# Decoder stack on one core: score tables built a stage earlier, and the second cross attention stepped two heads at a time

## The chip, the cores and the metric

The kernel runs on one core of one Trainium2 chip. The metric is the device time of one execution in microseconds (us); smaller is better. The engines are PE (TensorE, matmul), DVE (VectorE), ACT (ScalarE), POOL (GpSimd) and SP, which issues DMAs; each runs its own instruction stream in order, and they meet at semaphores.

## The reference, cut to what matters

Eight sequences of 256 tokens with 128 features pass through two decoder layers. Each layer is an attention, a cross attention against a context and a feed forward part. The part that the change touches is the second layer's cross attention (16 heads of 8 features, all 256 keys, a distance penalty) and the feed forward part ahead of it:

```
def _L1_xattn_ref(query, key, value, wq, bq, wk, bk, wv, bv, wo, bo, time_decay):
    ...
    scores = jnp.einsum('bhqd,bhkd->bhqk', Q, K) / jnp.sqrt(jnp.float32(Dk))
    pos = jnp.arange(S, dtype=jnp.float32)
    decay = -time_decay * jnp.abs(pos[:, None] - pos[None, :])
    scores = scores + decay[None, None, :, :]
    attn = jax.nn.softmax(scores, axis=-1)
    ctx = jnp.einsum('bhqk,bhkd->bhqd', attn, V)
    ...
```

The first layer's cross attention has the same form with a causal mask in place of the distance penalty.

## The kernel before, in words

The program is a chain of phases, each one or two blocks of five engine streams, with a barrier between blocks: linear attention, feed forward 0, causal cross attention (`cross_causal`), memory read, causal attention, feed forward 1, cross attention 1 (`cross`, with `causal` false), experts.

**First block of a cross attention (projections).** Four groups g = 0..3 of 512 tokens. PE projects keys (L1349) and values (L1351) of the context, turns the normalised tokens (L1358), picks them into stacks of four heads, 32 rows to a head (L1337, eight stacks to a group, two matmuls each), and projects the queries (L1367). DVE normalises two groups ahead (`normed`, L246) and moves stacks from PSUM to the tensors QS and KS (L1254), as ACT does (L1298). In cross attention 1, POOL also clears the score tables KX, MX and EX (L1167), and DVE fills their decay rows in `block_tables` in the middle of group 1 (L1187 to L1230, 52 small instructions). After the last stack PE issues 16 filler matmuls (L257), turns KX and EX by 12 transposes (L1379, L1384), and ACT copies them to SEL and EQ (L1320, L1324). In `cross_causal` the lines are L805, L807, L814, L793, L823, L713 and L761; POOL builds SEL there (L689) and the first four masked key blocks (L674).

**Second block of cross attention 1 (the heads).** There are 128 heads (8 sequences of 16). Each head is scored twice. The first time, as a "lead", PE scores queries against keys (L1450, `score_q`), adds the far part of the penalty (L1458, `off_blocks`) and the near part (L1472, `bias`, four matmuls over 32 columns of the array each), and DVE takes the row maxima (L1600). POOL packs the 16 maxima of a sequence (L1667, L1672), PE turns them (L1509, `maxima`), ACT copies them to MT. The second time PE scores keys against queries (L1430, `score`), subtracts the maxima and adds the far part (L1441, `less_max`), adds `bias`, and ACT takes the exponentials (L1687). Every fourth head is followed by `values` (L1522) in two halves t = 0 and 1; once a sequence ACT copies the collected output (L1693, `outputs`), and PE and DVE finish it (`tail1` L1535, `tail2` L1542, `tail3` L1548). L1430, L1441, L1450 and L1458 use 32 rows of the array each, rows 32*(h%4).

The lead runs 23 heads ahead. Leads take PSUM banks 0 to 2 in turn, heads take banks 3 to 5, so a lead a may start when the maximum of a-3 has been taken (`begin_ahead`), and a head may start when the exponential of three slots before is done (`begin`):

```
def begin(h):
    wait(pe, "exp", slot(h) - 2)
def begin_ahead(a):
    wait(pe, "max", a - 2)
```

One step of the loop has one head n: it scores n+1, subtracts the maxima of n, scores the lead n+23, adds the far part of the lead n+22, and ends with the biases of n (signals S to ACT) and of n+22 (signals A to DVE). `keep_busy` (L1558) are filler matmuls between the leads that run before the first head.

Of the kernel before, what the change touches and what calls it, by code (L numbers as in the profile page):

```python
# [6 lines left out]
ALU = mybir.AluOpType  # L7
# [7 lines left out]
P = 128  # L15
# [53 lines left out]
def build(nc, x, ctxT, wts, cols, rows, wup, wdown, cwd, out):  # L69
    with ExitStack() as ctx:  # L70
# [408 lines left out]
        def feed_forward(cx, L, func, eps, stats):  # L479
            cut, at = arena(cx, SCRATCH)  # L480
# [11 lines left out]
            with nc.Block() as block:  # L492
                @block.vector
                def _(dve):
# [10 lines left out]
                    for g in range(NG):  # L505
# [103 lines left out]
        LEAD = 23  # L609
# [3 lines left out]
        def cross_causal(cx, stats):  # L613
# [64 lines left out]
            with nc.Block() as block:  # L678
                @block.gpsimd
                def _(pool):  # L680
# [6 lines left out]
                                       pattern=[[1, P]], channel_multiplier=-1).then_inc(n_("table"), 1)  # L687
                    pool.wait_ge(n_("rows_of"), 1)
# [416 lines left out]
        def cross(cx, L, stats):  # L1105
# [19 lines left out]
            cut, at = arena(cx, 8300)  # L1125
            MASK = cut(P, BF16)
            MX = cut(2 * NV * P)
            MX5 = MX.rearrange("p (v t i r) -> p v t i r", v=NV, t=2, i=4)
            M = [cut(NBLK * H).rearrange("p (t h) -> p t h", t=NBLK) for _ in range(2)]
            DEC = cut(P)  # L1130
            gap = cut(P)
            start_of_rest = at[0]
            KX = cut(4 * KT * P)
            KX5 = KX.rearrange("p (g t i r) -> p g t i r", g=4, t=KT, i=4)
            EX = cut(2 * NV * P)
            EX5 = EX.rearrange("p (v t i r) -> p v t i r", v=NV, t=2, i=4)
            gapi = cut(P).bitcast(I32)
            posi = cut(2).bitcast(I32)
            pos = cut(2)
            dec = cut(4)  # L1140
            below = cut(5)
            inside = cut(4)
            side = cut(12).rearrange("p (s r) -> p s r", s=3)
            lhs = cut(2 * 16).rearrange("p (t r x) -> p t r x", t=2, r=4)
            rhs = cut(4 * 16).rearrange("p (v t r x) -> p v t r x", v=2, t=2, r=4)
# [14 lines left out]
            with nc.Block() as block:  # L1160
                @block.gpsimd
                def _(pool):
                    zero, table = n_("zeroed"), n_("table")
                    values_cleared(pool, range(2), n_("ones"))
                    pool.wait_ge(n_("hn"), 2)
                    for t_ in (KX, MX, EX):
                        pool.memset(t_, 0.0).then_inc(zero, 1)  # L1167
                    pool.memset(below, 1.0).then_inc(zero, 1)
                    if causal:
                        pool.memset(MASK, 0.0).then_inc(zero, 1)  # L1170
                    else:
                        pool.iota(gapi, pattern=[[-1, P]], base=0, channel_multiplier=1).then_inc(n_("iota"), 1)
                        pool.iota(posi, pattern=[[P, 2]], base=0, channel_multiplier=1).then_inc(n_("iota"), 1)
                    pool.wait_ge(zero, 5 if causal else 4)
                    for g in range(4):
                        pool.memset(KX5[:, g, :, :, 2 * g:2 * g + 2], -1.0).then_inc(table, 1)
                    pool.affine_select(out=below, in_=below, compare_op=ALU.is_ge, fill=0.0, base=-1,
                                       pattern=[[32, 5]], channel_multiplier=-1).then_inc(table, 1)
                    if causal:
                        pool.affine_select(out=MASK, in_=MASK, compare_op=ALU.is_ge, fill=-BIG, base=0,  # L1180
                                           pattern=[[1, P]], channel_multiplier=-1).then_inc(table, 1)

                def block_tables(dve):

                    s = n_("d")
                    dve.wait_ge(n_("table"), 5)
                    dve.tensor_tensor(inside, below[:, 1:5], below[:, 0:4], ALU.subtract).then_inc(s, 1)  # L1187
                    decay_rows(dve, s)

                def decay_rows(dve, s):  # L1190

                    dve.wait_ge(sem("rows_loaded"), 16)
                    dve.tensor_scalar(dec[:, 0:1], row("decay"), 1.0, None, ALU.mult).then_inc(s, 1)
                    dve.tensor_tensor(side[:, 0, :], below[:, 0:4], below[:, 1:5], ALU.add).then_inc(s, 1)
                    dve.wait_ge(n_("iota"), 2)
                    dve.tensor_copy(gap, gapi).then_inc(s, 1)
                    dve.tensor_copy(pos, posi).then_inc(s, 1)
                    dve.wait_ge(s, 5)
                    dve.tensor_copy(dec[:, 1:2].bitcast(F32R), dec[:, 0:1]).then_inc(s, 1)
                    dve.tensor_scalar(side[:, 0, :], side[:, 0, :], -1.0, None, ALU.add).then_inc(s, 1)  # L1200
                    dve.tensor_scalar(side[:, 1, :], below[:, 0:4], 0.0, 1.0, ALU.mult, ALU.add).then_inc(s, 1)
                    dve.tensor_scalar(side[:, 2, :], below[:, 0:4], 0.0, -1.0, ALU.mult, ALU.add).then_inc(s, 1)
                    dve.scalar_tensor_tensor(out=gap, in0=gap, scalar=-1.0, in1=gap, op0=ALU.mult,
                                             op1=ALU.max).then_inc(s, 1)
                    dve.wait_ge(s, 10)
                    dve.tensor_tensor(dec[:, 2:3], dec[:, 0:1], dec[:, 1:2], ALU.subtract).then_inc(s, 1)
                    dve.wait_ge(s, 11)
                    dve.tensor_scalar(DEC, ident[:, :], dec[:, 0:1], -1.0, ALU.mult, ALU.mult).then_inc(s, 1)
                    for t in range(2):
                        for x in range(2):  # L1210
                            dve.tensor_scalar(lhs[:, t, :, x], inside, pos[:, t:t + 1], -1.0, ALU.mult, ALU.mult)\
                                .then_inc(s, 1)
                            dve.tensor_scalar(lhs[:, t, :, 2 + x], inside, dec[:, 1 + x:2 + x], None, ALU.mult)\
                                .then_inc(s, 1)
                        for v in range(2):
                            of = side[:, (0, 1, 2)[v - t], :]
                            for x in range(2):
                                dve.tensor_scalar(rhs[:, v, t, :, x], of, dec[:, 1 + x:2 + x], None, ALU.mult)\
                                    .then_inc(s, 1)
# [1317 lines left out]
```

## Time and profile before

| | us |
|---|---|
| median of 3 runs | 974.64 |
| lowest, highest | 972.62, 975.93 |
| the profiled execution, its own time | 974.84 |
| its span in the trace | 973.1 |
| PE busy | 889.3 (91%) |
| DVE, ACT, POOL busy | 526.0, 405.5, 185.1 |

The span is what the trace shows between the first and the last instruction; the execution's own time is 1.74 us longer. Matmuls are pipelined and their records overlap, so PE's busy share says where PE is at work, not how fast; the distance between the starts of records says how fast.

### The profile page before, as it was taken

The page shows a single profiled execution, that of the slowest core. Times are in us where ns is not written, and L with a number is a line of the kernel's source. Part 1 is how long each engine was busy: PE and PEld are TensorE (multiplying, and loading weights), DVE is VectorE, ACT ScalarE, POOL GpSimd, SP SyncE. Part 2 cuts the span into 40 slices and gives each one's busy share as a digit, 9 for nine tenths or more (in the row PEclk, how much of TensorE's full clock was granted, in tenths as well). Part 3 has the DMA queues.
Part 4 walks back from the last instruction along what each step waited for, and adds up shares of the span by engine and source line. Part 5 has one row for each costly group of instructions (what it writes and reads, how often), then busy time and mean ns, then how long its engine had stood idle before and what let it go on. Part 6 is the DMA issues. An engine that isn't in the chain of part 4 may idle for free. (4 is left out here: it accounts for less than half of the span.)

```text
span 973.1 us, 18340 instructions
## 1 busy us (share of the span) xinstructions
PE 889.3 (91%) x7230; PEld 536.0 (55%) x7230; DVE 526.0 (54%) x1384; ACT 405.5 (42%) x741; POOL 185.1 (19%) x325
## 2 busy tenths in 40 slices
PE   3789789999998889999968999999989999999996
PEld 2547456777774555554645556555554444444442
DVE  4562756555523977995373665666235133443354
ACT  2343344555556643123344065555544633333310
POOL 4305516444303103641110100100000000000000
PEclk9999899999999999998998999999999999999999
DMA  5000100000000000000000000000031687676777
GB/s 193 1 1 1 44 0 2 2 1 1 2 1 1 1 1 0 1 1 0 21 24 1 1 4 3 3 3 4 2 114 67 135 184 163 145 167 141 163 171 175
DMA packets 12677, 47.27 MB, mean 49 GB/s; under 512 B 1840, under 2 KB 3888, under 8 KB 8496
## 3 DMA queue, kind: packets, MB, share of 16 engines
q1 hardware_dynamic: 12592, 46.10, 19.4%
q8 instruction: 58, 0.95, 0.4%
q14 instruction: 27, 0.22, 0.1%
HBM read 44.52 MB, written 1.57 MB: 47 GB/s over the span
## 5 line engine op out<-in xcount | busy, mean ns | idle before, releaser
L2421 PE MATMUL PS<-AR 128*128 128x512 f32 x256 | 126.6, 594 | 4.8 <-DVE AR L2330 4.8
L2391 PE MATMUL PS<-AR 128*128 128x512 f32 x256 | 126.2, 593 | 0.0
L1600 DVE TENSOR_REDUCE AR<-PS 128x2 f32<-128x512 f32 x128 | 88.5, 691 | 65.5 <-PE PS L1472 63.8
L1687 ACT ACTIVATE AR<-PS 128x512 f32<-128x512 f32 x128 | 76.4, 597 | 66.6 <-PE PS L1472 66.4
L1078 ACT ACTIVATE AR<-PS 128x384 f32<-128x384 f32 x128 | 62.7, 491 | 58.7 <-PE PS L886 58.7
L2330 DVE TENSOR_TENSOR AR<-AR,VA 128x512 f32<-128x512 f32 x64 | 43.8, 691 | 79.0 <-PE PS L2421 47.9
L2421 PEld LDWEIGHTS PS<-AR 128*128 128x128 f32 x256 | 48.3, 190 | 67.4 <-issue 57.2
L2391 PEld LDWEIGHTS PS<-AR 128*128 128x128 f32 x256 | 48.3, 190 | 58.7 <-issue 57.8
L674 POOL TENSOR_TENSOR RING<-KS,AR 128x1024 fp32r<-128x1024 f32 x32 | 60.6, 1897 | 54.1 <-PE PS L886 27.7
L990 DVE TENSOR_REDUCE AR<-PS 128x2 f32<-128x512 f32 x64 | 43.6, 688 | 45.8 <-PE PS L866 42.6
L1430 PE MATMUL PS<-QS,KS 32*128 32x256 f32 x256 | 63.5, 327 | 2.9 <-ACT AR L1687 1.6
L257 PE MATMUL PS<-identb 128*128 128x512 bf16 x222 | 56.0, 393 | 9.0 <-PEq L90 9.0
L1450 PE MATMUL PS<-KS,QS 32*128 32x256 f32 x256 | 63.8, 328 | 0.0
L1458 PE MATMUL PS<-EQ,SEL 32*128 32x256 f32 x256 | 63.7, 328 | 0.0
L1441 PE MATMUL PS<-MT,SEL 32*128 32x256 f32 x256 | 63.7, 328 | 0.0
L2350 ACT ACTIVATE VA<-PS 128x512 f32<-128x512 f32 x64 | 38.0, 597 | 56.3 <-PE PS L2391 56.2
L1472 PE MATMUL PS<-AR 128*32 128x64 f32 x2048 | 59.9, 226 | 0.0
L1430 PEld LDWEIGHTS PS<-QS,KS 32*128 32x128 f32 x256 | 37.5, 183 | 37.5 <-issue 23.4
L880 PE MATMUL PS<-MT,SEL 128*128 128x384 f32 x128 | 56.6, 442 | 0.6 <-ACT MT L1073 0.6
L1472 PEld LDWEIGHTS PS<-AR 128*32 128x32 f32 x2048 | 35.5, 109 | 20.4
L2122 POOL TENSOR_TENSOR AR<-AR 128x1152 f32<-128x1152 f32 x16 | 34.7, 2172 | 39.9 <-DVE AR L2108 25.5
L1522 PE MATMUL PS<-AR,VA 128*32 128x256 f32 x512 | 39.3, 380 | 1.8 <-ACT AR L1693 1.8
(350 smaller groups left out, 1814.7 us busy)
## 6 DMA issues: line engine op xcount, KB each, us to landing
AR<-gates SPq DMA_DIRECT2D x64, 512.0 KB, 6.5
AR<-in_ctxT SPq DMA_DIRECT2D x8, 256.0 KB, 3.1
AR<-in_wup SPq DMA_DIRECT2D x8, 256.0 KB, 4.9
AR<-in_wdown SPq DMA_DIRECT2D x8, 256.0 KB, 6.1
W<-in_wts SPq DMA_DIRECT2D x2, 768.0 KB, 9.0
X<-in_x SPq DMA_DIRECT2D x4, 256.0 KB, 3.9
out_x<-AR SPq DMA_DIRECT2D x4, 256.0 KB, 2.1
RO<-in_rows SPq DMA_DIRECT2D x1, 738.0 KB, 6.4
```

Source lines behind the costliest of these rows:

```text
L674: pool.tensor_tensor(held(n).rearrange("p (i k) -> p i k", i=4), over(KS[:, c:c + S].bitcast(F32), 4, 1), over(BAND, S, 2), ALU.mult)\
L880: pe.matmul(to[:, 0:NCOL], SEL[:, (h % H) * P:(h % H + 1) * P], MT[:, m:m + NCOL], start=True, stop=True, skip_group_check=True)
L1078: act.activation(PT[:, h % 8, 0:NCOL], PS[:, 3 + slot(h) % 3, 0:NCOL], ACT.Exp)\
L1430: pe.matmul(PS[:, 3 + slot(h) % 3, t * S:t * S + S - q0], KS[r:r + 32, bass.ds(stack_col(b, g) + t * P, P)], QS[r:r + 32, bass.ds(stack_co ...
L1441: pe.matmul(PS[:, 3 + slot(h) % 3, t * S:t * S + S - q0], SEL[r:r + 32, k * P:(k + 1) * P], MT[r:r + 32, m0 + q0:m0 + S], start=False, sto ...
L1450: pe.matmul(PS[:, a % 3, c0:c0 + KEYS[t]], QS[r:r + 32, bass.ds(stack_col(b, g) + t * P, P)], KS[r:r + 32, bass.ds(stack_col(b, g), KEYS[t])],
L1458: pe.matmul(PS[:, a % 3, S * t:S * t + S], SEL[r:r + 32, t * P:(t + 1) * P], EQ[r:r + 32, S * t:S * t + S], start=False, stop=True, skip_g ...
L1472: last = pe.matmul(to, DEC[:, c_], over(gap[:, c_], 2), start=False, stop=True, skip_group_check=True)
L1600: dve.tensor_reduce(M[b % 2][:, :, pos_], PS[:, a % 3, 0:NCOL].rearrange("p (x c) -> p x c", x=NBLK), AX_X, ALU.max).then_inc(n_("max"), 1)
L1687: act.activation(PT[:, h % 8, 0:NCOL], PS[:, 3 + slot(h) % 3, 0:NCOL], ACT.Exp)\
L2391: pe.matmul(to, WU[:, k * P:(k + 1) * P], chunk(HT, c), start=True, stop=True)\
L2421: pe.matmul(acc(c), WD[:, k * P:(k + 1) * P], hw[n % 3], start=False, stop=True, skip_group_check=True).then_inc(m_("down"), 1)
```

## The change

1. The tables (KX, MX, EX, the decay row DEC and the distances `gap`) of cross attention 1 move into a tensor TAB that also lives during feed forward 1. POOL clears and fills them there (`tables_filled`), ahead of its clearing of the value tensor; DVE fills the decay rows there in three parts, after the row statistics of groups 0, 1 and 2 (`decay_begun`, `decay_factors`, `decay_placed`).
2. In cross attention 1 the 12 transposes stand at the start of the projections, followed by 8 filler matmuls (14 before); ACT copies SEL and EQ right after the statistics; the first stack waits for these copies. The 16 fillers, the transposes and the copies at the block's end are gone.
3. In `cross_causal` POOL waits until DVE has normalised all four groups before it builds SEL and the masked keys.
4. The head loop of cross attention 1 has 64 steps of two heads n, n+1 and two leads n+22, n+23. `values` follows every step, a half each; `tail1`, `tail2`, `tail3` and `maxima` stand after or ahead of even steps m = 6, 10, 14 and 14.

```
-        LEAD = 23
+        LEAD = 22
...
                     pool.affine_select(out=MASK, in_=MASK, compare_op=ALU.is_ge, fill=-BIG, base=0,
                                        pattern=[[1, P]], channel_multiplier=-1).then_inc(n_("table"), 1)
+                    pool.wait_ge(n_("hn"), NG)
                     pool.wait_ge(n_("rows_of"), 1)
...
                             dve.bn_stats(ST[:, 6 * k:6 * k + 6], X[:, k * D:(k + 1) * D]).then_inc(n_("stats"), 1)
+                        if tab and g < 3:
+                            (decay_begun, decay_factors, decay_placed)[g](dve, tab, n_)
...
+                    if tab:
+                        tables_filled(pool, tab, n_)
                     values_cleared(pool, range(2, B), sem(f"v{L}_filled"))
...
-                        if g == 1 and not causal:
-                            block_tables(dve)
...
-                    warm(pe, bank(1, 0), 14)
+                    if not causal:
+                        selections()
+                    warm(pe, bank(1, 3), 14 if causal else 8)
...
-                    pe.wait_ge(n_("table"), 5)
-                    if not causal:
-                        warm(pe, bank(0, 0), 16)
-                        pe.wait_ge(n_("decay_rows"), 16)
...
+                    def step(heads, leads):
+
+                        if heads and heads[0] % H == 0:
+                            pe.wait_ge(n_("exp"), max_slot(heads[0] // H) + 1)
+                        for t in range(2):
+                            for k in range(2):
+                                if heads:
+                                    if t == 0:
+                                        begin(heads[k])
+                                    score(heads[k], t)
+                                if leads:
+                                    if t == 0:
+                                        begin_ahead(leads[k])
+                                    score_q(leads[k], t)
+                            for k in range(2):
+                                if heads:
+                                    less_max(heads[k], t)
+                                if leads and not causal:
+                                    off_blocks(leads[k], t)
+                        for h in heads:
+                            bias(3 + slot(h) % 3, True).then_inc(n_("S"), 1)
+                        for a in leads:
+                            bias(a % 3, False).then_inc(n_("A"), 1)
...
-                        step(at_most(n + 1), n, at_most(n + LEAD), at_most(n + LEAD - 1) if n else None)
-                        if n >= 5 and n % 4 == 1:
-                            values((n - 5) // 4, 0)
-                        if n >= 6 and n % 4 == 2:
-                            values((n - 6) // 4, 1)
+                        step([n, n + 1], [n + LEAD, n + LEAD + 1] if n + LEAD < NH else [])
+                        if n >= 4:
+                            values(n // 4 - 1, n % 4 // 2)
```

The steps of the loop on PE, first before: one step of one head, with `values` behind it. Names in brackets are the semaphores waited on, under the name each was first given in the program: in this listing y0_aT is ACT's exponentials and y0_t1 is DVE's maxima.

```order
L1430 MATMUL PS<-QS1,KS1 128x256 [waits y0_t1,y0_aT]
L1441 MATMUL PS<-MT1,SEL1 128x256
L1450 MATMUL PS<-KS1,QS1 128x256
L1458 MATMUL PS<-EQ1,SEL1 128x256
L1430 MATMUL PS<-QS1,KS1 128x256
L1441 MATMUL PS<-MT1,SEL1 128x256
L1450 MATMUL PS<-KS1,QS1 128x256
L1458 MATMUL PS<-EQ1,SEL1 128x256
L1472 MATMUL PS<-AR7 32x2x32 x8
L1522 MATMUL PS<-AR7,VA 32x256 [waits y0_aT]
L1522 MATMUL PS<-AR7,VA 32x256 x3
```

The same place after the change, the first 12 rows of one step of two heads; here y0_pv is the exponentials and y0_turned the maxima, and L1460, L1480, L1471 and L1488 are the former L1430, L1450, L1441 and L1458.

```order
L1460 MATMUL PS<-QS1,KS1 128x256 [waits y0_pv]
L1480 MATMUL PS<-KS1,QS1 128x256 [waits y0_turned]
L1460 MATMUL PS<-QS1,KS1 128x256 [waits y0_pv]
L1480 MATMUL PS<-KS1,QS1 128x256 [waits y0_turned]
L1471 MATMUL PS<-MT1,SEL1 128x256
L1488 MATMUL PS<-EQ1,SEL1 128x256
L1471 MATMUL PS<-MT1,SEL1 128x256
L1488 MATMUL PS<-EQ1,SEL1 128x256
L1460 MATMUL PS<-QS1,KS1 128x256
L1480 MATMUL PS<-KS1,QS1 128x256
L1460 MATMUL PS<-QS1,KS1 128x256
L1480 MATMUL PS<-KS1,QS1 128x256
```

Four more far parts and 16 bias matmuls follow, of the two heads first and of the two leads last. There was one wait point at the head of a step; now there are four, one at each of the first four matmuls.

The end of the projections of cross attention 1 on PE before: the last stack, the fillers, the transposes and the barrier.

```order
L1337 MATMUL PS<-parts_1,PICK 128x512
L257 MATMUL PS<-identb 128x512 [waits a0_mv]
L257 MATMUL PS<-identb 128x512 x15
L1379 MATMUL PS<-ident,AR 128x128 [waits a0_proj,a0_att,a0_hT]
L1379 MATMUL PS<-ident,AR 128x128 x7
L1384 MATMUL PS<-ident,AR 128x128 x4
L1160 UNCONDITIONAL_BRANCH
```

The start of the same block after the change (L1373 and L1378 are the transposes, L1391 is the first projection).

```order
L1351 UNCONDITIONAL_BRANCH [waits barrier_Pool_Activation_PE_DVE_SP_release]
L1373 MATMUL PS<-ident,TAB 128x128 [waits w4_loaded]
L1373 MATMUL PS<-ident,TAB 128x128 x7
L1378 MATMUL PS<-ident,TAB 128x128 x4
L257 MATMUL PS<-identb 128x512 x8
L1391 MATMUL PS<-AR,W 128x512 [waits a0_attT]
```

The transposes moved from the end of the block to its start, and the wait for DVE's table rows went with them into the barrier ahead of the block.

## Rows read from the trace of the kernel before

**Rows 1.** Stretches: us, then busy time of each engine, granted clock, DMA

```profile
107.53:121.22 13.69, 9.39 (x33) 6.54 (x32) 9.89 (x16) 4.85 (x8) 6.33 (x4) 0.75 0.07 20
121.22:140.13 18.91, 16.20 (x73) 11.29 (x72) 10.67 (x21) 11.25 (x19) 0.00 (x1) 1.00 0.00 0
492.38:500.42 8.04, 6.98 (x34) 5.02 (x32) 5.20 (x13) 4.75 (x8) 0.00 (x0) 1.00 0.10 33
500.42:533.51 33.09, 23.88 (x101) 15.82 (x100) 16.81 (x73) 12.94 (x22) 0.00 (x0) 0.85 0.00 0
536.20:560.27 24.07, 23.98 (x306) 13.37 (x306) 15.27 (x23) 0.72 (x2) 3.68 (x10) 1.00 0.01 1
560.27:687.90 127.63, 121.78 (x3019) 75.64 (x3019) 78.94 (x136) 70.75 (x124) 8.69 (x48) 1.00 0.01 3
687.90:712.32 24.42, 23.39 (x375) 13.56 (x371) 2.95 (x11) 14.64 (x27) 1.44 (x8) 1.00 0.01 2
```

**Rows 2.** Timeline, DVE in cross attention 1: start, us, engine, line

```profile
502.01 0.15 DVE L1187 TENSOR_TENSOR AR<-AR 128x4 f32<-128x4 f32 x1
...
508.06 0.49 DVE L1230 COPY AR<-AR 128x64 f32<-128x64 f32 x4
```

**Rows 3.** Timeline, end of feed forward 1 (DVE) and first block behind it (ACT)

```profile
480.86 0.69 DVE L511 TENSOR_TENSOR X<-PS,AR 128x512 f32<-128x512 f32 x1 [1.98 <-PE PS L581]
...
487.93 0.69 ACT L1304 ACTIVATE parts<-PS,CO 128x512 fp32r<-128x512 f32 x1 [2.34 <-PE PS L1349]
```

**Rows 4.** Timeline, normalising a group beside POOL and with POOL idle

```profile
109.34 3.74 POOL L674 TENSOR_TENSOR RING<-KS,AR 128x1024 fp32r<-128x1024 f32 x2 [1.07 <-DVE KS L713]
...
111.24 4.29 DVE L246 TENSOR_SCALAR AR<-X,MV,RS 128x128 f32<-128x128 f32 x4
...
495.79 1.11 DVE L246 TENSOR_SCALAR AR<-X,MV,RS 128x128 f32<-128x128 f32 x4
```

**Rows 5.** Timeline of four steps of the head loop, PE, DVE and ACT

```profile
565.90 0.38 PE L1430 MATMUL PS<-QS,KS 32*128 32x256 f32 x1
...
566.34 0.43 PE L1472 MATMUL PS<-AR 128*32 128x64 f32 x16
566.58 0.61 PE L1522 MATMUL PS<-AR,VA 128*32 128x256 f32 x8
566.72 0.60 ACT L1687 ACTIVATE AR<-PS 128x512 f32<-128x512 f32 x1 [0.63 <-PE PS L1472]
566.83 0.69 DVE L1600 TENSOR_REDUCE AR<-PS 128x2 f32<-128x512 f32 x1 [0.54 <-PE PS L1472]
567.13 0.38 PE L1430 MATMUL PS<-QS,KS 32*128 32x256 f32 x1
...
567.93 0.38 PE L1430 MATMUL PS<-QS,KS 32*128 32x256 f32 x1
...
568.07 1.49 DVE L1600 TENSOR_REDUCE AR<-PS 128x2 f32<-128x512 f32 x2 [0.54 <-PE PS L1472]
...
568.91 0.35 PE L1430 MATMUL PS<-QS,KS 32*128 32x256 f32 x1
...
570.14 0.38 PE L1430 MATMUL PS<-QS,KS 32*128 32x256 f32 x1
```

**Rows 6.** Groups of instructions: busy us, mean ns, idle before them, releaser

```profile
L1600 DVE TENSOR_REDUCE AR<-PS 128x2 f32<-128x512 f32 x128 | 88.5, 691 | 65.5 <-PE PS L1472 63.8
```

**Rows 7.** Timeline, PE before the first head: biases of a lead, next lead

```profile
540.39 0.32 PE L1472 MATMUL PS<-AR 128*32 128x64 f32 x8
...
540.96 0.38 PE L1450 MATMUL PS<-KS,QS 32*128 32x256 f32 x1
```

**Rows 8.** Timeline, once-a-sequence work: `tail1`, the copy of `outputs`, `values` behind it

```profile
606.68 0.66 PE L1535 MATMUL PS<-ident,AR 128*128 128x128 f32 x4
607.27 0.38 PE L1430 MATMUL PS<-QS,KS 32*128 32x256 f32 x1
...
622.40 0.59 ACT L1693 ACTIVATE AR<-PS 128x512 f32<-128x512 f32 x1
...
623.13 0.64 PE L1522 MATMUL PS<-AR,VA 128*32 128x256 f32 x8 [0.21 <-ACT AR L1693]
```

More of the change, by code:

```diff
@@ new lines, in tables_filled @@
+        def tables_filled(pool, tab, n_):
+            zero, table = n_("zeroed"), n_("table")
+            for name in ("KX", "MX", "EX"):
+                pool.memset(tab[name], 0.0).then_inc(zero, 1)
+            pool.memset(tab["below"], 1.0).then_inc(zero, 1)
+            pool.iota(tab["gapi"], pattern=[[-1, P]], base=0, channel_multiplier=1).then_inc(n_("iota"), 1)
+            pool.iota(tab["posi"], pattern=[[P, 2]], base=0, channel_multiplier=1).then_inc(n_("iota"), 1)
+            pool.wait_ge(zero, 4)
+            for g in range(4):
+                pool.memset(tab["KX5"][:, g, :, :, 2 * g:2 * g + 2], -1.0).then_inc(table, 1)
+            pool.affine_select(out=tab["below"], in_=tab["below"], compare_op=ALU.is_ge, fill=0.0, base=-1,
+                               pattern=[[32, 5]], channel_multiplier=-1).then_inc(table, 1)
@@ L1102, in _, with cross @@
                     turned(B - 1)
[L1105 removed]
+        def cross(cx, L, stats, tab=None):
             causal = L == 0
@@ L1305, in high, with selections @@
                                        bias=(bq, col(f"bk{L}"))[k], scale=1.0).then_inc(n_("high"), 1)
+                    def selections():
+                        act.wait_ge(n_("selp"), KT)
+                        for x in range(KT):
+                            act.activation(SEL[:, x * 4 * P:(x + 1) * 4 * P], bank(1, x), ACT.Copy)\
+                                .then_inc(n_("sel"), 1)
+                        if not causal:
+                            act.wait_ge(n_("eqp"), 1)
+                            act.activation(EQ[:, :], bank(1, 2)[:, 0:NV * S], ACT.Copy).then_inc(n_("sel"), 1)
                     norm_stats_act(act, f"x{L}")
+                    if not causal:
+                        selections()
                     act.wait_ge(n_("bq"), 2)
@@ L1317, in _ @@
                     evict(range(8 * NG - 4, 8 * NG))
-                    act.wait_ge(n_("selp"), KT)
-                    for x in range(KT):
-                        act.activation(SEL[:, x * 4 * P:(x + 1) * 4 * P], bank(0, 1 + x), ACT.Copy)\
-                            .then_inc(n_("sel"), 1)
-                    if not causal:
-                        act.wait_ge(n_("eqp"), 1)
-                        act.activation(EQ[:, :], bank(0, 3)[:, 0:NV * S], ACT.Copy).then_inc(n_("sel"), 1)
+                    if causal:
+                        selections()
                 @block.tensor
@@ L1332, in stacks @@
                                 pe.wait_ge(n_("low"), 2 * g + (2, 1)[k])
+                            if j == 0 and not causal:
+                                pe.wait_ge(n_("sel"), KT + 1)
                             if j >= 4:
@@ L2452, in build, with from_tab @@
         phase(causal_attention, "m_stats")
-        phase(feed_forward, 1, ACT.Gelu_apprx_tanh, 1e-6, "a1_stats")
-        phase(cross, 1, "f1_stats")
+        with ExitStack() as held:
+            TAB = held.enter_context(nc.sbuf_tensor("TAB", [P, 2560], F32))
+            used = [0]
+            def from_tab(n):
+                used[0] += n
+                return TAB[:, used[0] - n:used[0]]
+            tab = score_tables(from_tab, KTILE, KTILE)
+            phase(feed_forward, 1, ACT.Gelu_apprx_tanh, 1e-6, "a1_stats", tab)
+            phase(cross, 1, "f1_stats", tab)
         with ExitStack() as cx:
```

233 lines of the change are left out of this document (107 added, 126 removed).

## The prediction, as written before the run

> **What bounds the kernel now.** I read the stretches first: they give each part's length, its busy time by engine and its granted clock [rows 1]. The head loop of cross attention 1 is the longest piece that the change rewrites: 24.07 us before the first head, 127.63 us for heads 0 to 105, which have leads beside them, 24.42 us for the last 22 heads. PE is busy in 121.78 of the 127.63 us, while DVE waits 65.5 us for PE ahead of its maxima [rows 6]. So PE's own work paces the loop, and DVE and ACT have room. The projections are different: in 107.53 to 121.22 and in 500.42 to 533.51 PE is busy 9.39 of 13.69 and 23.88 of 33.09 us, at a granted clock of 0.75 and 0.85 where their undisturbed sisters have 1.00. There DVE is what PE waits for.
>
> Then I read the timeline of single steps, for starts and not for durations, as matmul records overlap [rows 5]. The step at 565.90 has its first bias at 566.34: two rounds of four matmuls, .22 us a round. `values` starts .24 after the first bias, the next step .55 after `values`. So such a step takes 1.23, and one without `values` (567.13 to 567.93) .80. ACT starts .38 after the first bias (8 records of L1472 signal S), DVE .49 after it (8 more records signal A): 8 bias records cost .11, and a signal takes about .28 from its last record's issue. The last step waits: it starts .98 behind its predecessor, not .80, and .15 after the first of two maxima ends (568.07 plus .69 is 568.76, start 568.91). I take .15 as the way from DVE's or ACT's end to PE. Four heads take 4.24 us (565.90 to 570.14).
>
> **Tables built a stage earlier.** DVE's 52 table instructions fill 502.01 to 508.55 in the middle of the projections [rows 2], and PE stands behind them, first idle, then at the lower clock. Without them the last two groups should look like those of the causal cross attention, whose block does the same work and has no tables there: 18.91 us from the third group's first projection to the next block, against 33.09 [rows 1]. That one difference takes in the 6.5 us of DVE work, the clock, the 16 fillers, the 12 transposes and ACT's copies at the end: **-14.2**. Both blocks end on the same evictions.
>
> Where the work goes: DVE's last part, 16 copies (four took .49 with overlap, .41 apart), needs 1.7 us and goes into 1.98 us of idle ahead of 480.86 [rows 3], some .2 us to spare; the other two parts (1.5 and 3.3 us) have the longer gaps ahead of the earlier groups. If the cover were gone, the cost is the 1.7 us at most. POOL's clearing moves in front of its value clearing in feed forward 1, where POOL has nothing else and nobody waits until the barrier: nothing. In front of cross attention 1, 12 transposes (four take .59 [rows 8], so 1.8 us) replace 6 fillers of 512 columns (6 x 512 columns at 2.4 GHz, 1.3 us); ACT's three copies, .6 each, fit in the 2.34 us it idled ahead of 487.93 [rows 3]. I take 0, at most +.5.
>
> **POOL held back in the causal projections.** Normalising a group took DVE 4.29 us beside POOL's L674 and 1.11 us in cross attention 1, POOL idle [rows 4]. With POOL held until the fourth group is normalised, the second group should take the 8.04 us of its sister, not 13.69 [rows 1]: **-5.65**. Held back behind POOL's wait are four masked blocks, 1.9 us each (3.74 for two [rows 4]), and SEL, which I take for as long: some 9.5 us from about 112, so ready near 122; the first user is PE behind 140. Hidden. Bounds: 0 if DVE meets POOL elsewhere, -5.65 otherwise; I take the whole, as the same DVE instruction is in both rows.
>
> **The head loop.** Counting PE's work alone, a step of two heads has four rounds (.88), then 32 bias records; `values` starts after .24 plus .22 = .46 and ends the step after .55: 1.89 us, against 2.12 for two heads now. But the banks did not change: three for leads, three for heads. The fourth matmul of a step, the second lead's, needs the maximum of the first lead of the step just before, whose bias is third of four. From the first bias B: A at 24 records reaches DVE at B+.60 (.49 plus .11), the maximum takes .69, the way to PE .15: the fourth matmul starts at B+1.44. PE would be there at B+1.01. Behind it in the same stream are all the subtractions, the far parts and the second round of scores, and its own 32 rows need four matmuls in a row: .86 until the next first bias. A step is thus 1.44 + .86 = **2.30 us**, not 1.89. The second head, waiting for the exponential, is earlier: .38 + .60 + .15 = B+1.13. 53 steps give 121.9.
>
> Added per sequence: the first half of `values` waits for ACT's copy of the last sequence's output, which ACT starts only behind the exponential of the step's first head: .38 + .60 + .59 + .15 = B+1.72 [rows 5, 8], next step at B+2.27, not B+1.44: .83. `tail1` takes PE .59 (606.68 to 607.27) [rows 8] and shows .15 beyond the slack, `tail3` as much by the same row, `tail2` nothing; with `maxima` ahead, the second head waits for both exponentials (B+.38+.60+.60+.15 = B+1.73): .3. Sum 1.43, six times: 8.6. Heads 0 to 105 then take 130.5, against 127.63: **+2.9**.
>
> The last 11 steps have no leads. The second head's exponential rules: 1.13 + .86 = 1.99, 21.9 in all, plus about 2.7 of the same extras: 24.6 against 24.42, **+.2**. Before the first head, A comes after 8 records (DVE at B+.38): .38 + .69 + .15 + .86 = 2.08 us for two leads, where one takes 1.00 now; the biases and the filler in between (.57 now [rows 7], .68 with 16 records) fit. Eleven steps come to some 22.4 with the last filler; the priming step goes (.84 of PE), but step 0 now starts behind ACT's copy of the maxima (.28 + .59 + .15). I take the 24.07 us as unchanged: **0**.
>
> **Two rules against the rows.** PE changes between 32-row matmuls and full-height ones once a step: .80 less two rounds (.44) and two times .11 leaves .14 for it [rows 5]. The Trainium skill ("TensorEngine Tiling (Array Packing)", Key Properties) says that changing the tiling mode drains TensorE. By that rule alone half of 128 changes go and the loop gains 64 times .14, 9 us. The Trainium skill ("TensorE: Matmul & The Clock Gate", The mechanism) also says that matmuls start and end strictly in order, which speaks against this change: one held matmul holds all behind it. The drain is in my sum of PE's work; the order decides whether it is seen.
>
> **Sum.** 974.84 - 14.2 - 5.65 + 2.9 + .2 = 958.1 us. The profiled execution stood .2 above the median of 974.64, so against the median the saving of 16.7 gives 957.9; I say 958. A measurement of this kernel tells about .3% (3 us) from no change.
>
> **The rivals.**
> - *The banks don't hold the loop; PE's work does* (1 in 10). Steps of 1.89 with the tails in full view: 53 x 1.89 = 100.2, plus per sequence 1.26 for the copy, .6 each for `tail1`, `tail3` and `maxima` and .4 for `tail2`, 3.5 x 6 = 21: 121. That is -6.4; the last heads -2, the leads -5. Time 941. It speaks for it that DVE is idle half the stretch [rows 6]; against it, that PE already waits for a maximum once in four heads, with the signal given farther ahead than it will be [rows 5]. The skill's rule on the drain leads here.
> - *The second hold-up stays* (1 in 10). SEL and the masked blocks, later on POOL, or another DVE instruction takes up the delay in the causal projections; the second group keeps its 13.69. Time 964.
> - *Slower than before: PE's clock falls in the loop* (1 in 20). Each step now leaves PE idle .43 us of 2.30. At 1.2 GHz instead of 2.4 a step grows by its .86 of rounds and some .3 of biases, to 3.5 us. From 14 of the 53 steps on the saving of 16.7 is gone (14 x 1.2); with 20 the time is 982. Against it: the clock fell in stretches where PE idled for microseconds on end (4.3 of 13.69), and here no pause is longer than half a microsecond.
> - *The table move doesn't do what it says*: a part collides in feed forward 1 and shifts the barrier, +2 to +6, 962 (1 in 20).
>
> **How the numbers follow.** My own case has 7 in 10. Its range: a step of 2.30 is a sum of four rows, each good to .03; between 2.2 and 2.4 the loop moves by 5 us each way, so 952 to 964. The range of 8 in 10 leaves out the two far rivals: 948 to 968. Faster by over .3%: .93 (all but the clock case and a corner of the rest); within: .02; slower: .05.
>
> **What would show it.** Stack groups 3 and 4 of cross attention 1 in about 19 us to the next block, the clock at 1.00; the causal second group in 8; DVE's normalising near 1.1. In the loop: PE idle ahead of the second L1480 of a step, released by DVE's maximum, about .4 us a time; steps 2.3 us apart; 1.99 apart at the end, released by ACT. I am wrong if steps stand 1.9 apart, if the hold stands elsewhere, or if the granted clock drops.

## The result and the profile after

The changed kernel takes 947.59 us (median of 4, 944.97 to 949.26) against 974.83 us: a ratio of 0.972, interval 0.969 to 0.975. It is faster, by 27.2 us where 16.7 were forecast, and the time lies .4 us below the lower end of the forecast's range, 948. The profiled execution has a span of 946.8 us, 26.3 less than before.

The stretches, cut at the same places as in [rows 1] (us; busy time and records of PE, PEld, DVE, ACT, POOL; granted clock; DMA):

```profile
107.46:115.51 8.05, 6.97 (x34) 5.01 (x32) 5.20 (x13) 4.74 (x8) 3.47 (x2) 1.00 0.10 35
495.62:514.54 18.92, 16.21 (x74) 11.30 (x72) 10.67 (x21) 11.26 (x19) 0.01 (x1) 1.00 0.00 0
517.22:543.46 26.24, 25.41 (x280) 16.55 (x280) 14.18 (x22) 0.63 (x2) 3.70 (x10) 0.58 0.01 1
543.46:663.90 120.44, 114.66 (x3031) 77.79 (x3031) 74.80 (x135) 66.04 (x124) 8.68 (x48) 0.96 0.02 4
663.90:686.25 22.35, 20.93 (x376) 13.31 (x373) 3.38 (x11) 13.92 (x27) 1.45 (x8) 1.00 0.01 2
```

| stretch | before | after | difference | forecast |
|---|---|---|---|---|
| causal projections, second group | 13.69 | 8.05 | -5.64 | -5.65 |
| cross attention 1, third group to next block | 33.09 | 18.92 | -14.17 | -14.2 |
| front of cross attention 1 (PE's first matmul to the first projection) | 3.30 | 3.81 | +.5 | 0 |
| leads, up to the loop | 24.07 | 26.24 | +2.2 | 0 |
| heads 0 to 105 | 127.63 | 120.44 | -7.2 | +2.9 |
| last 22 heads | 24.42 | 22.35 | -2.1 | +.2 |
| sum | | | -26.4 | -16.75 |

The sum explains the span. Everything ahead of the loop came as forecast; the loop did not, in two opposite ways.

**The held matmul.** A step and the start of the next in PE's, DVE's and ACT's timeline in the loop (line numbers of the changed kernel: L1460 `score`, L1480 `score_q`, L1471 `less_max`, L1488 `off_blocks`, L1502 `bias`, L1554 `values`, L1626 maxima, L1713 exponentials). Columns: start, duration, engine, line, operation, tiles, shapes, count, idle time before:

```profile
554.83 0.65 PE L1502 MATMUL PS<-TAB 128*32 128x64 f32 x32
555.22 1.08 ACT L1713 ACTIVATE AR<-PS 128x512 f32<-128x512 f32 x2 [0.93 <-PE PS L1502]
555.30 0.61 PE L1554 MATMUL PS<-AR,VA 128*32 128x256 f32 x8
555.44 1.29 DVE L1626 TENSOR_REDUCE AR<-PS 128x2 f32<-128x512 f32 x2 [0.73 <-PE PS L1502]
555.85 0.38 PE L1460 MATMUL PS<-QS,KS 32*128 32x256 f32 x1
555.85 0.38 PE L1480 MATMUL PS<-KS,QS 32*128 32x256 f32 x1
555.87 0.38 PE L1460 MATMUL PS<-QS,KS 32*128 32x256 f32 x1
556.19 0.38 PE L1480 MATMUL PS<-KS,QS 32*128 32x256 f32 x1
...
556.41 0.28 PE L1488 MATMUL PS<-EQ,SEL 32*128 32x256 f32 x1
...
556.53 0.27 PE L1480 MATMUL PS<-KS,QS 32*128 32x256 f32 x1
556.65 0.27 PE L1488 MATMUL PS<-EQ,SEL 32*128 32x256 f32 x1
556.85 0.65 PE L1502 MATMUL PS<-TAB 128*32 128x64 f32 x32
```

Read it against [rows 5]. The first bias B is at 554.83; DVE starts at B+.61 (forecast B+.60). Three of the four scores of the next step start at 555.85, where PE gets to them; the fourth, the second lead's, starts at 556.19, B+1.36, .06 after the first of the two maxima ends (one takes .69: 555.44 + .69 = 556.13). That is the hold that was forecast. But it was forecast at B+1.44, and from there to the next bias it takes .66, not .86: the rounds start .22, .12 and .12 apart and the bias .20 behind the last. The step is 2.02, not 2.30.

**The copy of the output.** Once a sequence `values` waits for ACT's copy of the output, as in [rows 8] but longer:

```profile
567.26 0.65 PE L1502 MATMUL PS<-TAB 128*32 128x64 f32 x32
568.88 0.64 PE L1554 MATMUL PS<-AR,VA 128*32 128x256 f32 x8 [0.96 <-ACT AR L1719]
570.12 0.65 PE L1502 MATMUL PS<-TAB 128*32 128x64 f32 x32
```

L1719 is the copy, issued behind the fifth exponential. That step takes 2.86, with .96 us of idle, seven times.

**The lead phase.** The clock of this stretch is granted at 0.58, that is mostly at 1.2 GHz and not 2.4; in [rows 1] it was 1.00. The fall is seen in the distance of the biases:

```profile
517.89 0.43 PE L1502 MATMUL PS<-TAB 128*32 128x64 f32 x16
519.68 0.43 PE L1502 MATMUL PS<-TAB 128*32 128x64 f32 x16
521.48 0.65 PE L1502 MATMUL PS<-TAB 128*32 128x64 f32 x16
523.88 0.65 PE L1502 MATMUL PS<-TAB 128*32 128x64 f32 x16
```

1.80 us apart, then 2.40, with the same 16 records at .65 and not .43; it stays so through the first head steps, of which two take 2.83 and the third 2.53. Before it fell, PE had pauses of under half a microsecond in every step of 1.80, with one filler matmul for two leads; PE's records cover 3.11 of the 3.18 us from the start of the phase to 520.40. In [rows 7] a lead is a step of its own and has its own filler.

**The rest.** In feed forward 1 the last table part (L561, L566) lies where it was forecast, against [rows 3], with .35 us to spare:

```profile
473.12 0.48 DVE L561 COPY TAB<-TAB 128x64 f32<-128x64 f32 x4
...
474.34 0.49 DVE L566 COPY TAB<-TAB 128x64 f32<-128x64 f32 x4
475.18 0.69 DVE L602 TENSOR_TENSOR X<-PS,AR 128x512 f32<-128x512 f32 x1 [0.35 <-PE PS L676]
```

In the causal projections DVE's normalising is the 1.1 us of its sister in [rows 4], and POOL's SEL starts right behind it:

```profile
110.87 1.10 DVE L246 TENSOR_SCALAR AR<-X,MV,RS 128x128 f32<-128x128 f32 x4
```

```profile
112.04 1.89 POOL L785 CAST SEL<-AR 128x2048 fp32r<-128x2048 f32 x1 [7.86 <-DVE AR L246]
113.90 7.45 POOL L769 TENSOR_TENSOR RING<-KS,AR 128x1024 fp32r<-128x1024 f32 x4
```

DVE's maxima, [rows 6], wait less for PE, and `values` are the only matmuls of the loop with a sizeable wait of their own (groups of the page: busy, mean ns, idle before):

```profile
L1626 DVE TENSOR_REDUCE AR<-PS 128x2 f32<-128x512 f32 x128 | 82.9, 687 | 60.5 <-PE PS L1502 60.4
...
L1480 PE MATMUL PS<-KS,QS 32*128 32x256 f32 x256 | 55.2, 357 | 0.1
...
L1554 PE MATMUL PS<-AR,VA 128*32 128x256 f32 x512 | 39.8, 384 | 7.0 <-ACT AR L1719 7.0
```

The hold itself is hardly in such a list: L1480 shows .1 us of idle, because the records of the three matmuls ahead of it overlap the pause. The list of weight loads (PEld) of L1480 puts only 1.2 us down to DVE's maxima. The size of the hold is read from the starts.

### The profile page after: what moved, and what is told of

It is laid out like the page before. It is cut to its first block and busy times, and to the rows that moved or that the text cites. A ratio compares the mean times of both kernels' runs of the same rounds, so it can differ in the third digit from the quotient of the medians.

```text
span 946.8 us, 18180 instructions
## 1 busy us (share of the span) xinstructions
PE 873.3 (92%) x7196; PEld 536.3 (57%) x7196; DVE 517.2 (55%) x1384; ACT 399.5 (42%) x741; POOL 184.8 (20%) x325
## 5 line engine op out<-in xcount | busy, mean ns | idle before, releaser
L1626 DVE TENSOR_REDUCE AR<-PS 128x2 f32<-128x512 f32 x128 | 82.9, 687 | 60.5 <-PE PS L1502 60.4
L1713 ACT ACTIVATE AR<-PS 128x512 f32<-128x512 f32 x128 | 71.1, 596 | 62.5 <-PE PS L1502 62.5
L1086 DVE TENSOR_REDUCE AR<-PS 128x2 f32<-128x512 f32 x64 | 43.6, 688 | 45.8 <-PE PS L962 42.6
L769 POOL TENSOR_TENSOR RING<-KS,AR 128x1024 fp32r<-128x1024 f32 x32 | 60.4, 1893 | 40.8 <-PE PS L982 27.7
L257 PE MATMUL PS<-identb 128*128 128x512 bf16 x200 | 52.8, 404 | 7.9 <-PEq L90 7.9
L1480 PE MATMUL PS<-KS,QS 32*128 32x256 f32 x256 | 55.2, 357 | 0.1
L1502 PE MATMUL PS<-TAB 128*32 128x64 f32 x2048 | 47.4, 233 | 0.0
L1554 PE MATMUL PS<-AR,VA 128*32 128x256 f32 x512 | 39.8, 384 | 7.0 <-ACT AR L1719 7.0
L1460 PE MATMUL PS<-QS,KS 32*128 32x256 f32 x256 | 45.0, 336 | 0.7 <-ACT MT L1706 0.7
L1488 PE MATMUL PS<-EQ,SEL 32*128 32x256 f32 x256 | 44.4, 311 | 0.0
L1502 PEld LDWEIGHTS PS<-TAB 128*32 128x32 f32 x2048 | 34.4, 116 | 11.0 <-issue 2.5
L1480 PEld LDWEIGHTS PS<-KS,QS 32*128 32x128 f32 x256 | 35.7, 204 | 8.4 <-issue 4.4
L1460 PEld LDWEIGHTS PS<-QS,KS 32*128 32x128 f32 x256 | 27.7, 188 | 20.6 <-ACT AR L1713 14.3
```

The source lines that it names most:

```text
L257: pe.matmul(to, identb[:, :], over(identb[:, :], 4), start=True, stop=True, skip_group_check=True)
L769: pool.tensor_tensor(held(n).rearrange("p (i k) -> p i k", i=4), over(KS[:, c:c + S].bitcast(F32), 4, 1), over(BAND, S, 2), ALU.mult)\
L1460: pe.matmul(PS[:, 3 + slot(h) % 3, t * S:t * S + S - q0], KS[r:r + 32, bass.ds(stack_col(b, g) + t * P, P)], QS[r:r + 32, bass.ds(stack_co ...
L1480: pe.matmul(PS[:, a % 3, c0:c0 + KEYS[t]], QS[r:r + 32, bass.ds(stack_col(b, g) + t * P, P)], KS[r:r + 32, bass.ds(stack_col(b, g), KEYS[t])],
L1488: pe.matmul(PS[:, a % 3, S * t:S * t + S], SEL[r:r + 32, t * P:(t + 1) * P], EQ[r:r + 32, S * t:S * t + S], start=False, stop=True, skip_g ...
L1502: last = pe.matmul(to, DEC[:, c_], over(gap[:, c_], 2), start=False, stop=True, skip_group_check=True)
```

## The experiments

Times are medians of four; the kernel before ran beside each group of them at 976.4, 976.0 and 975.6. All start from the changed kernel unless said otherwise. The changed kernel itself did not run beside them: a difference from its 947.59 is good to 1 or 2 us, as the kernel before reads .8 to 1.6 us higher there, and a smaller part of it is read from the traces.

**1. The loop of before with the new tables.**

```
-                    for n in range(0, NH, 2):
-                        step([n, n + 1], [n + LEAD, n + LEAD + 1] if n + LEAD < NH else [])
+                    for n in range(NH):
+                        step(at_most(n + 1), n, at_most(n + LEAD), at_most(n + LEAD - 1) if n else None)
```

> The changed kernel with the head loop of before (one head per step, lead of 23); the tables and the hold-back of POOL stay changed. Theory read from the two traces: leads, heads 0 to 105 and the last heads went from 176.1 to 169.0 us, so this kernel takes 7.1 us more than the changed one, 954.7. Rival, the forecast as it stood (the new loop costs 3.1 us and the tables gave more than 19.85): this kernel is faster than the changed one, about 944.5.

Measured: 954.49 (952.3 to 954.86), ratio 0.976, interval 0.971 to 0.982. The new loop is worth 7 us, where the forecast had it cost 3. The lead phase here, one filler to one lead, ran at a clock of 1.00:

```profile
514.88:538.95 24.07, 23.97 (x307) 13.36 (x306) 15.28 (x23) 0.72 (x2) 3.69 (x10) 1.00 0.01 1
```

**2. The order of a step's biases.**

```
-                        for h in heads:
-                            bias(3 + slot(h) % 3, True).then_inc(n_("S"), 1)
-                        for a in leads:
-                            bias(a % 3, False).then_inc(n_("A"), 1)
+                        for k in range(2):
+                            if leads:
+                                bias(leads[k] % 3, False).then_inc(n_("A"), 1)
+                            if heads:
+                                bias(3 + slot(heads[k]) % 3, True).then_inc(n_("S"), 1)
```

> Only the order of the four biases of a step changes: first lead, first head, second lead, second head. Theory (three lead banks hold the fourth matmul): the first lead's signal comes after 8 bias records and not 24, .23 us earlier, so the fourth matmul starts 1.13 us behind the first bias, not 1.36, and a step takes 1.79 instead of 2.02; some 45 steps of 53 are unheld otherwise, so 937.5 us. Rival (PE's own work sets the step, the order of the same 32 records is nothing): 947.6, steps of 2.02 stay.

Measured: 943.34 (941.32 to 944.12), ratio 0.966, interval 0.960 to 0.972. That interval reaches the changed kernel's 0.972, so the trace has to decide. A plain step takes 1.82 us: the ring of three lead banks holds the step, since the same 32 records in another order shorten it by .20. The total gain, 4.3 us, is less than half of the 10 expected. Only three steps of the eight in a sequence are plain. In others the hold is covered: with `tail1` a step takes 2.28 before and 2.27 after the edit, with `tail2` 2.09 and 2.06, with `tail3` 2.33 both times, so there PE's own work decides; the steps with the copy wait and with `maxima`, where exponentials come .1 later now, grow by .11 each. A sequence of eight steps takes 17.68 us, not 18.10.

**3. ACT's copy one exponential earlier.**

```
-                        exponentials(n)
                         if b and m == 4:
                             outputs(b - 1)
+                        exponentials(n)
```

> ScalarE copies the finished output of a sequence ahead of the exponential of the fifth head of the next, not behind it. Theory: PE's wait of .96 us for that copy, once in seven of the eight sequences, goes and the exponentials have room, 1.1 us of step time each: 7 x 1.1 = 7.7, 940 us. Rival (the copy now delays that exponential by .6, and its bank holds the second head of the next step): gains half at most, 944 or no change.

Measured: 940.32 (939.59 to 941.46), 7.3 us less. The wait of `values` for L1719 is gone, and the step that had it takes 2.02 us, not 2.86; the copy lies in time in which ACT waited:

```profile
565.73 0.61 ACT L1719 ACTIVATE AR<-PS 128x512 f32<-128x512 f32 x1
566.78 1.08 ACT L1713 ACTIVATE AR<-PS 128x512 f32<-128x512 f32 x2 [0.45 <-PE PS L1502]
```

**4. Two fillers per step of the lead phase.**

```
                         step([], [a, a + 1])
-                        keep_busy(1)
+                        keep_busy(2)
```

> Two fillers of 512 columns per step of the lead phase instead of one, as many per lead as before the change. Theory (the granted clock fell to its lower level there because of the idle time between the steps): the clock stays up, the 11 steps take 1.80 us each (26.2 down to about 21.5 us in all) and the first head steps 2.02 instead of 2.83, so 940.5 us. Rival (the fall has another reason, such as the idle ahead of the block): the clock falls as before and the fillers show, 11 x .2 to .4, so 948 to 952.

Measured: 940.55 (937.13 to 946.48), 7.0 us less. The lead phase and the start of the loop run at the upper level, with all steps 1.80 apart (the first row is the stretch that took 26.24):

```profile
516.16:536.91 20.75, 20.07 (x292) 12.39 (x292) 14.19 (x22) 0.64 (x2) 3.70 (x10) 1.00 0.01 2
536.91:560.00 23.09, 21.78 (x604) 14.84 (x604) 14.18 (x22) 14.20 (x25) 1.45 (x8) 1.00 0.02 4
```

Six profiles have one filler for two leads (the changed kernel, experiments 2, 3, 6, 7 and 8), and in each the clock fell in the lead phase; four have two fillers (experiments 4, 5, 9 and 10), and in none did it fall there. The 1.05 us of idle ahead of the phase, in which PE starts the new block, stands in the profile of experiment 5 too, so it alone is not the cause. The spread of the times is wide: in the slowest of the four, the profiled one, the clock fell in the last heads instead:

```profile
670.00:680.00 10.00, 10.00 (x108) 5.99 (x106) 0.85 (x3) 3.83 (x8) 0.00 (x0) 0.50 0.00 0
```

**5. All three together.** Edits 2, 3 and 4 in one kernel.

> The changed kernel with all three edits tried before: biases in the order first lead, first head, second lead, second head; the copy of the output ahead of the fifth exponential; two fillers per step of the lead phase. Theory (they act at different places): a sequence of the loop takes 5 plain steps of 1.82 less one, 4 x 1.82 + 2.27 + 2.06 + 2.58 + 2.33 = 16.5 us instead of 18.1, the last copy wait gives 1.1 more, the lead phase and the low clock 7: 947.6 - 10.4 - 1.1 - 7 = 929 us. Rival (removing one hold uncovers another, the exponentials): 934 to 937.

Measured: 925.90 (923.95 to 928.31), ratio 0.947, interval 0.942 to 0.952. The gains add up to 929, and some 3 us more lie ahead of the loop: 2.1 of them arise at the end of causal attention 1, where the clock varies from one execution to the next (a mean of .66 over 10 us in the profile of the changed kernel, .83 in this one). Experiment 10, the same kernel, doesn't have them.

**6. POOL not held back in the causal projections.**

```
-                    pool.wait_ge(n_("hn"), NG)
                     pool.wait_ge(n_("rows_of"), 1)
```

> The changed kernel without the new wait of POOL in the causal projections. Theory (that wait is worth the 5.65 us by which the second group got shorter): 953.2 us, the group back at 13.7. Rival (POOL's later start costs something elsewhere that would now come back, or the barrier absorbs it): under 951.

Measured: 954.71 (950.96 to 959.26), 7.1 us more. DVE's normalising is at 4.3 us again, with POOL at work on the masked keys (L769) beside it, and PE waits for DVE behind it; the second group takes 13.95 us. The total is no finer a measure than the spread allows: in the profiled one of the four the clock also fell in the last heads.

```profile
107.09 5.60 POOL L769 TENSOR_TENSOR RING<-KS,AR 128x1024 fp32r<-128x1024 f32 x3 [1.07 <-DVE KS L808]
108.99 4.30 DVE L246 TENSOR_SCALAR AR<-X,MV,RS 128x128 f32<-128x128 f32 x4
114.03 3.75 PE L888 MATMUL PS<-RING,PICK 128*128 128x512 f32 x8 [4.25 <-DVE QS L808]
```

**7. The tables back in cross attention 1.** The kernel before with the new loop and the new wait of POOL. The lines show how it differs from the changed kernel.

```
-                        if tab and g < 3:
-                            (decay_begun, decay_factors, decay_placed)[g](dve, tab, n_)
...
+                        if g == 1 and not causal:
+                            block_tables(dve)
```

> The kernel before with the new head loop and the new wait of POOL, but with the tables built inside cross attention 1 as before. Theory (the move is worth 14.18 us in the last two projection groups and costs .5 at the front): 947.6 + 13.7 = 961.3 us. Rival (the lower clock of the lead phase hangs on what stands ahead of it, the lead phase then takes its time otherwise): 2 to 5 us away from that.

Measured: 959.85 (956.92 to 969.73), 12.3 us more, with a spread as large as the difference; the stretch itself is the better measure, third group to next block:

```profile
493.10:525.13 32.03, 22.76 (x102) 15.50 (x100) 16.84 (x73) 12.94 (x22) 0.01 (x1) 0.89 0.00 1
```

That stretch is 13.1 longer than with the tables moved, 1.1 less than in [rows 1], whose clock was .85. The price of the tables there depends on how long the clock stays down.

**8. A round of four more.** In each step the first group of scores is emitted twice, the same values written again.

```
                         for t in range(2):
-                            for k in range(2):
+                            for k in (0, 1, 0, 1)[:4 if t == 0 else 2]:
```

> In each step the first group of scores (one matmul per head and lead) is emitted twice, the same values written again: one round of four more per step, next to another round and not to a change of matmul height. Theory (such an inner round costs .12 us; the .20 to .22 of the first and last belong to the change between 32-row and full-height matmuls): 75 steps x .12 plus 1 for those at the low clock, 957.6 us. Rival (a round costs .22 as forecast): 964 or more. Third way (PE has room while it waits for the maximum): no change, which the order of the stream speaks against.

Measured: 955.38 (950.94 to 961.87), 7.8 us more. The total is a poor measure, as the spread is 11 us, and in the profiled execution, the fastest of the four, the clock was down for some 17 us from the lead phase on against 31 in the changed kernel. In the trace the held step is 2.14 and the unheld lead step 1.92, both .12 more: an inner round costs .12. It also shows that a held PE has no room for work that stands behind the held matmul: it comes on top.

**9. A bias between the rounds.** From the kernel of experiment 5, eight of a step's 32 bias records move between its two halves: the same work, with one more change from 32-row to full-height matmuls and back. The signal S of that head moves to its last `less_max`, in lines not shown here.

```
+                            if heads and t == 0:
+                                bias(3 + slot(heads[0]) % 3, True)
...
-                            if heads:
+                            if heads and k:
                                 bias(3 + slot(heads[k]) % 3, True).then_inc(n_("S"), 1)
```

> The combined kernel with the first head's bias (8 of a step's 32 records, full height) moved between the first and the second half of the step's 32-row rounds: the same work, one more change from 32-row to full-height matmuls and back per step of heads. The held matmul keeps its 1.15 us behind the first of the last biases. Theory (a change of height exposes what an inner round hides: .22 and .20 at the edges against .12 inside): behind the held matmul stand .96 us instead of .67, so a step takes 2.11 instead of 1.82, and 53 steps with leads 15 more: 941 us, up to 944 with the last heads. Rival (the change of height costs nothing, only the 8 records move): steps of 1.94 at most, 932.

Measured: 950.62 (948.12 to 950.93), 23 us more than the kernel of experiment 5 beside it (927.64, below). Plain steps are 2.25 apart, against 1.82 there and an expected 2.11 (L1559 is `values`):

```profile
548.43 0.54 PE L1502 MATMUL PS<-TAB 128*32 128x64 f32 x24
548.79 0.61 PE L1559 MATMUL PS<-AR,VA 128*32 128x256 f32 x8
549.33 0.38 PE L1460 MATMUL PS<-QS,KS 32*128 32x256 f32 x1
...
549.56 0.38 PE L1480 MATMUL PS<-KS,QS 32*128 32x256 f32 x1
549.78 0.28 PE L1488 MATMUL PS<-EQ,SEL 32*128 32x256 f32 x1
549.99 0.32 PE L1502 MATMUL PS<-TAB 128*32 128x64 f32 x8
550.24 0.38 PE L1460 MATMUL PS<-QS,KS 32*128 32x256 f32 x1
...
550.68 0.54 PE L1502 MATMUL PS<-TAB 128*32 128x64 f32 x23
```

The held matmul keeps its B+1.13 (548.43 to 549.56); from it to the late biases of the same step, at 550.68, it is 1.12 us, where experiment 10's timeline has .66. Of the .46, eight records account for .11, which leaves .35 for a change of height and back. The steps in which PE's own work decides, and where the same records cost nothing by moving, say the same: from experiment 10 to this one they go from 2.28 to 2.62 with `tail1`, from 2.06 to 2.40 with `tail2` and from 2.34 to 2.67 with `tail3`. The change and back costs about **.34 us**. Some 3 of the 23 us are not the edit's: in the profiled execution the clock was down for some 10 us in the first head steps, right behind a lead phase with two fillers:

```profile
540.00:545.00 5.00, 5.00 (x76) 3.05 (x77) 1.96 (x4) 1.60 (x3) 0.00 (x0) 0.50 0.00 0
```

**10. The kernel of experiment 5 again.**

> The combined kernel once more, beside the one with the bias in the middle. Theory: steps of 1.82, 926 us within 2. Rival (its first timing met the executions in which the clock did not fall in other stages by luck): 930.

Measured: 927.64 (926.61 to 928.98), ratio 0.949, interval 0.942 to 0.956. It stands, and with both timings it beats the changed kernel by 20 to 22 us. A plain step of it (L1627 maxima, L1714 exponentials):

```profile
544.76 0.65 PE L1502 MATMUL PS<-TAB 128*32 128x64 f32 x32
545.15 1.29 DVE L1627 TENSOR_REDUCE AR<-PS 128x2 f32<-128x512 f32 x2 [0.52 <-PE PS L1502]
545.26 1.09 ACT L1714 ACTIVATE AR<-PS 128x512 f32<-128x512 f32 x2 [0.72 <-PE PS L1502]
545.77 0.38 PE L1460 MATMUL PS<-QS,KS 32*128 32x256 f32 x1
...
545.91 0.38 PE L1460 MATMUL PS<-QS,KS 32*128 32x256 f32 x1
545.91 0.38 PE L1480 MATMUL PS<-KS,QS 32*128 32x256 f32 x1
...
546.57 0.64 PE L1502 MATMUL PS<-TAB 128*32 128x64 f32 x30
```

Now the second head and the second lead are both let go at 545.91, B+1.15, the one by ACT and the other by DVE, .13 after PE is there. Both rings hold it equally little: with .13 of hold left in a step, a larger gain has to come from PE's own work.

## Why the prediction was right or wrong

**Tables: right**, in mechanism and size (-14.17 for -14.2). The causal block as a sister was a measurement, not a guess, and took in stall, clock, fillers and transposes at once. Experiment 7 puts it at 12.3 us in time, as the clock's part varies. The front was to be at most +.5, and is .5: PE's 12 transposes and eight fillers run from 478.07 to 481.30, and the first projection starts at 481.88, behind the DMA; before, it started with the end of the fillers.

**Causal hold-back: right** (-5.64), shown by experiment 6. The rival's second hold-up did not come.

**The head loop: right in mechanism, wrong in size, and this is what took the forecast out of its range.** The step that failed is the sum "1.44 + .86 = 2.30 us". Its first part was right to .01 up to DVE's start; the way from DVE's end to PE was taken at .15 and is .06, so B+1.36. Its second part took "four rounds at .22". The .22 came from [rows 5], where a step has two rounds only: both stand next to a change of matmul height, and the row holds the rounds' price and the change's together. Experiment 8 gives .12 for a round away from the edges, experiment 9 gives .34 to .35 for a change and back. With these the old row closes as well: two rounds .24, 16 records .22, one change .34 make the .80 of a step without `values`. I had split the same .80 into .44 for rounds and .14 for the change. The rounds are as many as before per head and the changes are halved, so the part that the edit saves was taken for less than half of its size. Redone: 1.36 + .66 = 2.02. Over 53 steps that is 14.8 us less.

The Trainium skill's rule that a changed tiling mode drains TensorE ("TensorEngine Tiling (Array Packing)", Key Properties) is borne out in that each change has a price; whether a drain makes it, no run here shows. At .34 a pair, half of 128 pairs are 21.8 us of PE's work, not the 9 worked out ahead. The Trainium skill's rule that matmuls start in order ("TensorE: Matmul & The Clock Gate", The mechanism) agrees with the trace too, as all behind the held one waits. Both act at once: PE's work for a plain step with leads is 1.69 (the 1.82 of experiment 10 less the .13 in which PE is held), the step takes 2.02, and the .33 between them is the hold, of which experiment 2 removes .20.

**Extras per sequence: too small.** Forecast 1.43, found 18.10 - 8 x 2.02 = 1.94. The copy costs .84 over a plain step (forecast .83), but `maxima` and `tail3` .44 and .31 rather than .3 and .15, and `tail1` .26 rather than .15. A likely reason is that a shorter step leaves less slack for them: in experiment 2 `tail1` adds .45 to a step of 1.82.

**The last heads: the same step failed.** Steps without leads are 1.70 apart in the trace, not 1.99. ACT's exponential holds their second head, as forecast, but at B+1.04 and not B+1.13, with .66 behind it and not .86.

**The lead phase: wrong by 2.2, by two errors that partly cancel.** Its step was forecast at 2.08 and is 1.80, as the same rounds and the same way to PE are cheaper; with that alone the phase takes 20.75 (experiment 4), 3.3 under the forecast. The second error was that the clock was taken to stay up: it fell to 1.2 GHz and cost 5.5 us there, and 2.1 in the first head steps. The rival with 1 chance in 20 had the mechanism in the wrong stretch: its argument against, that no pause is longer than half a microsecond, did not keep the clock up here.

The rivals: PE's work as the bound (941) is refuted for plain steps by experiment 2, though it does hold where `tail1` or `tail2` are added; slower than before did not happen, but the clock took 7 us back (experiment 4); the tables collided with nothing in feed forward 1. The measured 947.6 lies nearer to the first rival's 941 than to the 958 of the forecast. That is no evidence for it: PE's work is 1.69 a step and not its 1.89, the hold adds .33, and the clock adds 7 us at another place.

## What to carry to other kernels

A duration read between two starts belongs to everything between them. Before multiplying a row by a new count, ask what in it stays once per step when the step gets longer, here the change between matmul heights. And where a loop waits on a ring of buffers, look at the order inside one step as well: the order of the biases took 4.3 us and the place of one copy 7.3, where the rewrite of the loop took 7; with the second filler, three edits of a few lines took 20 us more. When a rewrite spreads its fillers differently, read the granted clock of the stretch again.

## What the runs showed of the hardware

- A change from 32-row to full-height matmuls and back costs .34 us in this loop (experiment 9), nearly as much as three more rounds of four 32-row matmuls, at .12 each (experiment 8).
- The clock fell to its lower level in the lead phase of the changed kernel, where PE's records cover 3.11 of the 3.18 us ahead of the fall and no pause was longer than half a microsecond, and stayed there for some 31 us; it fell there in all six profiles with one filler in a step, for 17 to 31 us. With a second filler it stayed at the upper level in the lead phase in all four profiles (experiments 4, 5, 9 and 10), but in experiment 9 it fell in the first head steps behind it.
- DVE running beside POOL: the same four normalising instructions took 4.30 us while POOL built the masked keys (L769, some 1.9 us each) and 1.10 with POOL held back (experiment 6 and the changed kernel).
- A pause of PE can be absent from the list of waits: some .3 us in each plain step of the changed kernel show as .1 us of idle of L1480 in the whole run, since the records of the matmuls ahead overlap it.

What stays open: why the clock fell in the last heads in the profiled executions of experiments 4 and 6, and in the first head steps of experiment 9, and not in others; what in the chip makes the .34 us of a change of height; and how much of experiment 7's 12.3 us is clock.
